# The first block of a transformer kernel in another order: norms of all chunks ahead of the products, attention units after two chunks of queries

**Profile.** The page is one execution under the profiler, slowest core; times in us unless marked ns, Lnnn a source line. Parts: engine busy times, 40 slices in busy tenths (PEclk is TensorE's granted clock), DMA queues, the critical chain, the costliest instruction groups (busy, mean ns, idle before and its releaser), DMA issues. The chain is left out here.

```text
span 642.1 us, 12069 instructions; the slowest of 8 cores (616.5 to 642.1 us)
## 1 busy us (share of the span) xinstructions
PE 590.1 (92%) x4618; PEld 486.0 (76%) x4618; DVE 386.4 (60%) x866; ACT 331.6 (52%) x667; POOL 209.7 (33%) x185
## 2 busy tenths in 40 slices
PE   6588889997999999989899999999999999999975
PEld 5466669996564444477678999998789999997764
DVE  2425744656789999403644666665565766675565
ACT  1434446672247777862456556533476566632460
POOL 0228335432000000000027787820037778810020
PEclk7979989998999999998998888889998888899997
DMA  8960400000880000006742965542004945100000
GB/s 235 268 173 1 132 1 1 2 2 24 235 280 30 1 2 2 2 1 194 266 82 97 297 197 168 199 161 83 2 0 140 313 155 197 52 1 2 1 2 17
DMA packets 44514, 64.45 MB, mean 100 GB/s; under 512 B 7748, under 2 KB 37288, under 8 KB 44008
## 3 DMA queue, kind: packets, MB, share of 16 engines
q1 hardware_dynamic: 44456, 63.67, 31.9%
HBM read 59.92 MB, written 5.05 MB: 101 GB/s over the span
## 5 line engine op out<-in xcount | busy, mean ns | idle before, releaser
L1565 POOL TENSOR_TENSOR f_w1l<-raw,f_w1h 128x512 fp32r<-128x512 f32 x56 | 70.2, 1286 | 95.9 <-ACT f_w1h L1529 95.9
L1612 DVE CAST f_hh<-ps 128x256 fp32r<-128x256 f32 x112 | 47.4, 423 | 65.3 <-ACT ps L1550 65.3
L2249 DVE TENSOR_REDUCE self_mp<-ps 128x1 f32<-128x512 f32 x128 | 81.2, 685 | 5.7 <-PE ps L2057 3.2
L2200 ACT ACTIVATE self_pr<-ps 128x1024 f32<-128x1024 f32 x64 | 65.4, 1025 | 26.2 <-PE ps L2147 26.2
L1571 POOL TENSOR_TENSOR f_w2l<-raw,f_w2h 128x512 fp32r<-128x512 f32 x56 | 73.0, 1309 | 10.3 <-ACT f_w2h L1533 10.0
L1447 PE MATMUL ps<-f_xh,f_w1h 128*128 128x256 f32 x224 | 69.2, 309 | 0.0
L1447 PE MATMUL ps<-f_hh,f_w2h 128*128 128x256 f32 x224 | 67.9, 303 | 0.4 <-DVE f_hl L1614 0.4
L1448 PE MATMUL ps<-f_xl,f_w1h 128*128 128x256 f32 x224 | 67.9, 303 | 0.0
L1449 PE MATMUL ps<-f_xh,f_w1l 128*128 128x256 f32 x224 | 67.9, 303 | 0.0
L1448 PE MATMUL ps<-f_hl,f_w2h 128*128 128x256 f32 x224 | 67.8, 303 | 0.0
L1449 PE MATMUL ps<-f_hh,f_w2l 128*128 128x256 f32 x224 | 67.8, 303 | 0.0
(11 more groups left out here) (364 smaller groups left out, 1366.2 us busy)
## 6 DMA issues: line engine op xcount, KB each, us to landing
raw<-in_f_w SPq DMA_DIRECT2D x38, 1024.0 KB, 9.7
raw<-in_fa_w SPq DMA_DIRECT2D x2, 1024.0 KB, 13.0
self_kk<-self_keys SPq DMA_DIRECT2D x1, 2048.0 KB, 10.3
bias_table<-bias_by_offset SPq DMA_DIRECT2D x2, 616.0 KB, 9.8
x_tok<-in_x_rows SPq DMA_DIRECT2D x4, 256.0 KB, 5.5
square_a_sb<-in_square_a SPq DMA_DIRECT2D x1, 1024.0 KB, 8.9
rows_a<-in_rows_a SPq DMA_DIRECT2D x1, 1024.0 KB, 10.9
square_slots<-in_square_s SPq DMA_DIRECT2D x1, 1024.0 KB, 14.9
```

The lines of the kernel that those rows point to most:

```text
L1565: pool.tensor_tensor(piece1(w1l[:, s], q), piece1(raw1(e), q), piece1(w1h[:, s], q).bitcast(F32), ALU.subtract).then_inc(w1_split, 1)
L1612: dve.tensor_copy(hh[:, f % RING, :], full).then_inc(h_high, 1)
L2200: act.activation(pr[:, step // 2 % 2, :, heads[0]:heads[0] + 2, :].rearrange("p k h q -> p h k q"), m.ps[:, 2 * (step % 2):2 * (step % 2) ...
L2249: dve.tensor_reduce(mp[:, g % 2, i, j, half:half + 1], source, AX, ALU.max).then_inc(misc_free, 1)
```

**Timings so far.**

- time, median of 3 runs: 641.7 us (641.47 to 642.06)
- profiled execution: 643.89 us, span 642.1 us on core 2
- spans of the cores: 616.5 to 642.1 us
- TensorE busy: 590.1 us, 92%
- VectorE, ScalarE, GpSimd busy: 386.4, 331.6, 209.7 us
- HBM read: 59.92 MB, mean 101 GB/s

**Computes.**

```python
x = x + _L0_xattn_ref(_layernorm(x), ctx_1024, ...)   # the block that the change touches
# three attention and feed-forward pairs more follow

def _L0_xattn_ref(tgt, memory, ...):                  # C = 256, 8 heads, 77 context rows
    qkv = tgt @ qkv_w.T + qkv_b
    q, k, v = jnp.split(qkv, 3, axis=-1)
    scores = jnp.where(eye(N), scores_of(q, k), -jnp.inf)   # each token sees itself alone
    sa = (softmax(scores) @ v) @ sa_out_w.T + sa_out_b      # so this is v @ sa_out_w.T
    x = _ln(tgt + sa, ln1_g, ln1_b)
    qh, kh, vh = x @ wq.T + bq, memory @ wk.T + bk, memory @ wv.T + bv   # by heads
    a = softmax(qh @ kh.T / sqrt(d))
    ca = (a @ vh) @ mha_out_w.T + mha_out_b
    x = _ln(x + ca, ln2_g, ln2_b)
    ff = relu(x @ lin1_w.T + lin1_b) @ lin2_w.T + lin2_b
    return _ln(x + ff, ln3_g, ln3_b)
```

**Patch.** Five things, all in the first block but one wait on GpSimd in a later network and the loads. The norms and turns of all four chunks stand ahead of the products, and the weights' product stands behind the first two turns. The units begin when the first chunk's queries are there; the last turn and the queries of chunks 2 and 3 stand between the first units. Beside the units, norm 2's factor goes ahead of the exponential, its scaling behind the scores, and the third turn behind the unit's own turn. In the layer some steps move by one. The constants are loaded ahead of the second chunk and of the weights.

```diff
@@ units_tensor (scores_of)
+            if by_chunks and n % (CW // P * nr) == 0:
+                pe.wait_ge(q_evac, KD * (n // (CW // P * nr) + 1))
...
-        pe.wait_ge(q_evac, NCW * KD)
+        if not by_chunks:
+            pe.wait_ge(q_evac, NCW * KD)
...
             if n < NU:
                 scores_of(n)
             if beside:
-                beside(pe, n, early=True)
+                beside(pe, n, "scores")
...
                 turn(n - LAG)
+            if beside:
+                beside(pe, n, "turned")
             if n >= LAG + 1:
                 values(n - LAG - 1)
             if beside:
-                beside(pe, n, early=False)
+                beside(pe, n, "values")
@@ units_scalar: a call "turned" ahead of the exponential, then "exp" and "sums"
@@ units_vector: early=True becomes "scores", early=False "values"
@@ first_block, tensor
-        (the product of the weights stood here, bias first)
         turn0(0)
         turn0(1)
+        (the product of the weights, then the bias)
+        turn0(2)
+        turn0(3)
         product1(0)
-        turn0(2)
-        turn1(0)
         product1(1)
-        turn0(3)
-        turn1(1)
         pe.wait_ge(bias_evac, 1)
         context_ready(pe)
         xa.context_tensor(pe)
+        turn1(0)
         product1(2)
+        turn1(1)
+        product1(3)
         xa.queries_tensor(pe, 0)
         turn1(2)
-        product1(3)
         xa.queries_tensor(pe, 1)
-        turn1(3)
-        xa.queries_tensor(pe, 2)
-        xa.queries_tensor(pe, 3)
-        xa.units_tensor(pe, beside_tensor)
+        def beside(eng, n, after):
+            if n == 0 and after == "scores":
+                turn1(3)
+            if n in (1, 2) and after == "scores":
+                xa.queries_tensor(eng, n + 1)
+            if n == 3 and after == "scores":
+                xa.queries_taken(eng)
+            beside_tensor(eng, n, after)
+        xa.units_tensor(pe, beside)
@@ beside_tensor
-        if early and n >= 7 and n % 2 == 1:
+        if after == "turned" and n >= 7 and n % 2 == 1:
             turn2(pe, (n - 7) // 2)
-        if not early and n >= 5 and n % 2 == 1:
+        if after == "values" and n >= 5 and n % 2 == 1:
             projected(pe, (n - 5) // 2)
@@ beside_scalar
-        if early and n >= 6 and n % 2 == 0:
+        if after == "turned" and n >= 6 and n % 2 == 0:
             n2.factor(act, (n - 6) // 2)
@@ beside_vector
-        if not early and n >= 6 and n % 2 == 0:
+        if after == "scores" and n >= 6 and n % 2 == 0:
             scale2(dve, (n - 6) // 2)
@@ first_block, vector
         measure0(0)
         measure0(1)
         scale0(0)
+        scale0(1)
         measure0(2)
-        scale0(1)
-        dve.wait_ge(sv_full, 1)
+        measure0(3)
+        scale0(2)
+        scale0(3)
+        dve.wait_ge(sv_full, 2)
         dve.tensor_copy(bias, m.ps[:, 7, 0:D]).then_inc(bias_evac, 1)
         dve.wait_ge(bias_evac, 1)
         add1(0)
-        measure0(3)
-        scale0(2)
+        add1(1)
         scale1(0)
-        add1(1)
-        scale0(3)
         scale1(1)
+        xa.diagonal(dve)
         add1(2)
         scale1(2)
         add1(3)
         scale1(3)
-        xa.diagonal(dve)
@@ first_block, scalar: the same order; evac1(3) and queries 2 and 3 after the exponentials of units 0, 1 and 2
@@ layer_tensor (layer_scalar: evac2 and factor, layer_vector: add2 and scale2, one step later as well)
-            if s == 1:
+            if s == 2:
                 turn2(pe, NC - 2)
-            if s == 3:
+            if s == 4:
                 projected(pe, NC - 1)
-            if s == NF + 1:
+            if s == NF + 2:
                 turn2(pe, NC - 1)
@@ self_attention, gpsimd
+        pool.wait_ge(vector_set, 1)
@@ load
                 rows_of_x(0)
-                rows_of_x(1)
                 sp.dma_start(m.ident[:, :], io["ident"]).then_inc(const_in, 16)
-                send_square(sp, "v")
                 sp.dma_start(m.vec[:, :], io["vec"]).then_inc(const_in, 16)
                 sp.dma_start(m.row_bso[:, :], io["a_bso"]).then_inc(const_in, 16)
+                rows_of_x(1)
+                send_square(sp, "v")
                 rows_of_x(2)
                 rows_of_x(3)
```

More of the change, by code:

```diff
@@ L656, in units_scalar @@
                                m.ps[0:S2, 4:4 + low_heads // 4, :].rearrange("s j (h q) -> s j h q", q=P), ACT.Copy).then_inc(t_evac_low, 1)
+            if beside:
+                beside(act, n, "turned")
             if n < NU:
@@ L662, in units_scalar @@
             if beside:
-                beside(act, n, early=True)
+                beside(act, n, "exp")
             if n >= LAG + 1:
@@ L673, in units_scalar @@
             if beside:
-                beside(act, n, early=False)
+                beside(act, n, "sums")
     def gpsimd(pool):
@@ L729, in units_vector @@
             if beside:
-                beside(dve, n, early=True)
+                beside(dve, n, "scores")
             if LAG <= n < NU + LAG and low_heads < hv:
@@ L743, in units_vector @@
             if beside:
-                beside(dve, n, early=False)
+                beside(dve, n, "values")
     def result(eng, end):
@@ L752, in cross_attention @@
     part.queries_tensor, part.queries_scalar = queries_tensor, queries_scalar
+    part.queries_taken = lambda eng: eng.wait_ge(q_evac, NCW * KD)
     part.units_tensor, part.units_scalar, part.units_vector = units_tensor, units_scalar, units_vector
@@ L873, in tensor @@
     def tensor(pe):
-        wsv, wso = m.weight(pe, "v", "wsv"), m.weight(pe, "v", "wso")
         ready(pe)
[L876 to L883, removed]
         def turn0(c):
@@ L910, in tensor @@
         turn0(1)
+        wsv, wso = m.weight(pe, "v", "wsv"), m.weight(pe, "v", "wso")
+        for i in range(KD):
+            for k in range(KD):
+                pe.matmul(m.ps[:, 6, i * D:(i + 1) * D], wsv[:, k, i * P:(i + 1) * P], wso[:, k, :], start=k == 0, stop=False)
+            mm = pe.matmul(m.ps[:, 6, i * D + i * P:i * D + (i + 1) * P], m.ident[:, :], m.ident[:, :], start=False, stop=True)
+        mm.then_inc(sv_full, 1)
+        for k in range(KD):
+            pe.matmul(m.ps[:, 7, 0:D], m.col("a_bsv", k).broadcast_to([P, P]), wso[:, k, :], start=k == 0, stop=False)
+        pe.matmul(m.ps[:, 7, 0:D], m.ones[0:1, 0:P], m.row_bso[:, :], start=False, stop=True).then_inc(sv_full, 1)
+        turn0(2)
+        turn0(3)
         product1(0)
-        turn0(2)
-        turn1(0)
         product1(1)
-        turn0(3)
-        turn1(1)
         pe.wait_ge(bias_evac, 1)
@@ L944, in turn2, with beside_tensor @@
         turn(pe, 7, tok[:, of(c)]).then_inc(t2_full, 1)
-    def beside_tensor(pe, n, early):
-        if early and n >= 7 and n % 2 == 1:
+    def beside_tensor(pe, n, after):
+        if after == "turned" and n >= 7 and n % 2 == 1:
             turn2(pe, (n - 7) // 2)
-        if not early and n >= 5 and n % 2 == 1:
+        if after == "values" and n >= 5 and n % 2 == 1:
             projected(pe, (n - 5) // 2)
@@ L1027, in scalar @@
     def scalar(act):
[L1028 to L1031, removed]
         def evac0(c):
@@ L1041, in evac1, with beside @@
                                bias=m.col("ln1_b", k), scale=m.col("ln1_g", k)).then_inc(n1_evac, 1)
+        ready(act)
+        n0.factor(act, 0)
         n0.factor(act, 1)
         evac0(0)
+        evac0(1)
         n0.factor(act, 2)
-        evac0(1)
+        n0.factor(act, 3)
+        act.wait_ge(sv_full, 1)
+        act.activation(w[:, :, :], m.ps[:, 6, :].rearrange("p (i d) -> p i d", i=KD), ACT.Copy).then_inc(sv_evac, 1)
+        evac0(2)
+        evac0(3)
         n1.factor(act, 0)
-        n0.factor(act, 3)
-        evac0(2)
+        n1.factor(act, 1)
+        xa.context_scalar(act)
         evac1(0)
-        n1.factor(act, 1)
-        evac0(3)
+        n1.factor(act, 2)
         evac1(1)
-        xa.context_scalar(act)
-        n1.factor(act, 2)
         xa.queries_scalar(act, 0)
+        n1.factor(act, 3)
         evac1(2)
-        n1.factor(act, 3)
         xa.queries_scalar(act, 1)
[L1060 to L1063, removed]
+        def beside(eng, n, after):
+            if n == 0 and after == "exp":
+                evac1(3)
+            if n in (1, 2) and after == "exp":
+                xa.queries_scalar(eng, n + 1)
+            beside_scalar(eng, n, after)
+        xa.units_scalar(act, beside)
         layer_scalar(act)
@@ L1078, in high_source, with beside_scalar @@
         act.activation(xh[:, c % 2], n2T[:, c % 2], ACT.Copy).then_inc(src_high, 1)
-    def beside_scalar(act, n, early):
-        if early and n >= 6 and n % 2 == 0:
+    def beside_scalar(act, n, after):
+        if after == "turned" and n >= 6 and n % 2 == 0:
             n2.factor(act, (n - 6) // 2)
-        if early and n >= 7 and n % 2 == 1:
+        if after == "exp" and n >= 7 and n % 2 == 1:
             evac2(act, (n - 7) // 2)
-        if not early and n >= 7 and n % 2 == 1:
```

(17 more changed lines are left out.)

**Forecast.** The prediction took a chain across TensorE, VectorE and ScalarE ahead of the units as the bound. A 16.5 us gain there, 12 after 4.5 us of queries repaid, plus 5 in the units, gave 17: about 625 us, between 616 and 632.

**After the run.** New time over old: 0.968, so faster.

| | before | after |
|---|---|---|
| time, median of 4 runs | 641.59 us (638.58 to 642.06) | 619.51 us (616.09 to 622.64) |
| ratio | | 0.968 (0.964 to 0.972) |
| profiled execution | 643.89 us, span 642.1 us | 616.09 us, span 614.3 us (core 5) |

The medians are 22.1 us apart. Three marks in the traces show where it was won. Each is averaged over the eight cores: the first scores of the attention units, the first matmul of the feed-forward layer, and ScalarE's first copy of keys in the network that follows the block.

A forecast was written before the change was run, and what follows sets the result against it.

The forecast's parts named there:

- What bounds the kernel there: Ahead of the first block's eight attention units: one chain across TensorE, VectorE and ScalarE binds, not any engine's work.
- The clock: Ahead of the units, from 30 to 40 us: TensorE's 1.2 GHz level costs some 5 us.
- The first scores at 37 us: Start of the attention units: first scores at 37 us instead of 53.52, a gain of 16.5 us.
- The 18 us from there on: From the weights' product's end near 17 us to the first scores: turns, products, context and queries sum to 18 us.
- the 2 us allowed for waits: Ahead of the first scores: 2 us of waits allowed, since norms, factors and the diagonal lie under other work.
- The queries "repaid" among the units: Turn 3 and queries 2 and 3, 4.5 us of TensorE, move among the units and are repaid there, leaving 12 us.
- The places beside the units: In the units, norm 2's earlier factor and scaling and later turn: two waits of 2 us, clock 1 us, 5 us together.
- Nothing given back: The layer behind the units is TensorE's, fully busy, so it gives back none of the gain.
- The feared way to the other side: Start waits for loads at 1.2 GHz, doubling 18 us; queries stretch units 4.5 us, data waits 5: about 643 us; slower 0.02.

**Why the prediction was right in its direction and its cause, and too small by 5 us.**

The main cause of the measured 22 us is the order of the work ahead of the first attention unit. With that order alone in the old kernel the units' first scores came 13.6 us earlier and the block's end 13.4 us; with the order alone put back in the new kernel the end came 14.8 us later. Starting the units before all queries are taken is worth 4.2 us, the order of loads 3.2 and the places of norm 2 beside the units 2.4, each measured by undoing it in the changed kernel, on one execution each; with the 14.8 the four sum to 24.6, over 21.8, since they overlap in part. The 13.4 us of the order hold both the waits that it removes and what the clock lost to those waits.

- **What bounds the kernel there.** It was said that a chain over three engines sets the start of the units, not any engine's work. Right. TensorE waited 10.9 us between the first turn and the first scores on core 2 before, and 0.4 us in that stretch after, because norms, factors and scalings of one chunk now run under another chunk's matmuls.

- **The clock.** It was put at some 5 us of loss. Right in size: with useless matmuls in two gaps of the old kernel, which leave the data's path as it was, the clock stood at 1.00 on all cores from 30 to 40 us, chunk 2's product took 1.99 us where it had taken 3.76, and the block ended 4.5 us earlier. Before, on core 2, the granted clock was 0.52 (nearly all at the 1.2 GHz level) from 30 to 40 us after a stretch with 4.22 us of matmuls in 10; after the change TensorE is 9.47 us busy in that stretch and the clock is 1.00, the 2.4 GHz level. The Trainium skill, TensorE: Matmul & The Clock Gate, in its part on the HAM clock gate, says that "the default state is throttled, and activity releases the throttle"; the two traces and the filled gaps agree. Not all of the clock's loss is gone: until some 14 us the changed kernel's rows take about twice what they take later (1.94 us for the eight matmuls of two turns, then 1.09), which costs some 2.5 us, an estimate from these rows.

- **The first scores at 37 us.** They came at 31.4, 5.6 us earlier than that. On core 2 (31.86) the miss of 5.1 splits so. The weights' product was taken to end near 17 us as before, but turns and product ended at 15.99, since the first factor no longer waited to 9.68 us for the constants; the prediction did not price the new order of loads, which is worth 3.2 us. The 18 us from there on were a sum of durations of rows, and took 15.5 without waits: a row of matmuls lasts 1.89 us but the next starts 1.73 behind it, and the context took 2.6 us, not 3.3 (it had been scaled from 4.9 us, taken at a clock of 0.52). And the 2 us allowed for waits were 0.4.

- **The queries "repaid" among the units.** 4.5 us were taken off the gain, as if work of TensorE moved behind the first scores brought nothing. This step failed. With all queries put ahead again the scores came 7.25 us later, the units behind them took 3.1 us less, and the layer started 4.1 us later. So the move bought 7.25 us at the scores, not 4.5, and was paid back with 3.1. The last norm (1.50 us of wait), the last copy of queries (0.93) and the first softmax (0.78) had each left TensorE idle; with the move, the units and the queries fill each other's waits.

- **The places beside the units.** They were counted at 5 us, two waits and the clock, and are worth 2.4. With the old places put back in the new kernel TensorE waited 6.0 us for normalised chunks between 54 and 80 us on one core, at a clock down to 0.77. With the new ones this wait is gone and the clock there is 1.00, but 4.0 us came back as waits for VectorE's copy (2.4) and for ScalarE's evacuation (1.6), which the prediction assumed away.

- **Nothing given back.** Right. The stretch from the layer's start to the next network took 64.3 us before and 63.6 after.

The errors add up as follows. The forecast was 12 us from the chain with the queries taken off, 5 from the places, nothing from the overlap of queries and units, nothing from the layer: 17. With all queries ahead of the units the new kernel's scores came at 38.65 us, 14.9 earlier than the old kernel's (forecast 12), and its units took 38.3 us for 40.3, 2.0 less (forecast 5). Moving the queries in among the units brought 4.1 more (forecast 0) and the layer 0.7 (forecast 0): 21.7, against 21.8 measured at the block's end. The overlap, put at nothing, is the term furthest off. That the time of 619.5 us lies within the stated range of 616 to 632 owes something to luck, since 3 us too much for the places stood against 7 too little for the chain and the overlap.

The feared way to the other side, a dense start at half clock that waits for loads, came only in its first part: TensorE ran at about half speed to some 14 us, but with the load queue at a share of 0.98 from 10 to 20 us it was busy for all 10.00 us, and by 16 us its rows were at full speed.

**What to carry to other kernels.**

When several engines work on chunks in a fixed order, look at each wait of the engine that should be busy, and put between a chunk's two steps the steps of other chunks that are ready; here that was worth 13 us of 22 at the block's end without any change in the work. Start the next stage with the first chunk that is ready, and put the remaining chunks' work between its first steps even if it is the bound engine's own, since it fills the waits at such a seam (last norm, last copy, first softmax); here that was worth 4 us. Price such a change by the spacing of starts, not by sums of durations, and do not subtract moved work whole. Hold a granted clock of 1.00 against the durations of equal rows before you rely on it.

**What the runs showed of the hardware that was not expected.**

VectorE's scaling of 128x256 took up to 3.5 times as long where GpSimd was at work at the same time. The source view of that line, before (core 2) and after, gives ns as minimum, median and maximum:

```profile
L789 DVE TENSOR_SCALAR first_tok<-first_tok,n_mv,n_rs x8: 405/409/414, 24.2 to 48.0; 128x256 f32<-128x256 f32 x8
```

```profile
L797 DVE TENSOR_SCALAR first_tok<-first_tok,n_mv,n_rs x8: 381/409/1428, 22.2 to 33.1; 128x256 f32<-128x256 f32 x8
```

The long ones fall where GpSimd adds to the chunk before (`first_tok<-first_tok,rows_a`); on the timeline of core 2:

```profile
26.82 1.27 POOL L1298 TENSOR_TENSOR first_tok<-first_tok,rows_a 128x512 f32<-128x512 f32 x1
...
27.67 1.92 DVE L797 TENSOR_SCALAR first_tok<-first_tok,n_mv,n_rs 128x256 f32<-128x256 f32 x2 [0.60 <-ACT n_rs L791]
28.16 1.27 POOL L1300 TENSOR_TENSOR first_tok<-first_tok,rows_a 128x512 f32<-128x512 f32 x1
```

A pair of scalings took 1.92 us; before the change the same chunk's pair took 0.74, with GpSimd idle. The Trainium skill, SBUF — State Buffer, Who interferes with whom, says that VectorE and GpSimd share one pair of ports under an exclusive lock; the trace agrees, 1428 ns against 409, though no run here moved GpSimd's work away to show it. In the old order the scaling of chunk 2 stood clear of GpSimd; the denser order makes them meet, and TensorE's remaining 0.41 us of wait ends on just this scaling.

The granted clock in the profile can miss a stretch at the lower level. Between 8 and 14 us it reads 1.00 on core 2 of the changed kernel, where eight matmuls of two turns take 1.94 us that take 1.09 us at 15.99 us; on core 1 it reads 0.52 and 0.62 from 8 to 12 us, with the same 1.94 us.
